# A graph-attention layer with a mixture-of-experts feed-forward: gathers, loads of x and edge loads posted in another order and from other queues

**Profile.** The page is one execution under the profiler, slowest core; times in us unless marked ns, Lnnn a source line. Parts: engine busy times, 40 slices in busy tenths (PEclk is TensorE's granted clock), DMA queues, the critical chain, the costliest instruction groups (busy, mean ns, idle before and its releaser), DMA issues. The chain is left out here.

```text
span 1758.3 us, 43179 instructions
## 1 busy us (share of the span) xinstructions
PE 1411.7 (80%) x11466; PEld 1034.7 (59%) x11466; DVE 1260.5 (72%) x4200; ACT 972.4 (55%) x2704; POOL 932.3 (53%) x994
## 2 busy tenths in 40 slices
PE   5805887878777877778787887798469999999997
PEld 4604665666666666566665666634246767676665
DVE  6526988888889887888888887889925445453544
ACT  3537777767777776777676776538422231313221
POOL 0157777777777777777777777070024232323201
PEclk9957999989989898998999998999779999999999
DMA  6444444444444444444444444072356132213300
GB/s 193 135 113 112 111 107 108 108 108 110 108 109 108 108 110 108 109 110 108 108 110 107 109 110 105 6 239 74 76 147 197 33 83 78 78 45 73 80 0 7
DMA packets 134255, 177.87 MB, mean 101 GB/s; under 512 B 59653, under 2 KB 103408, under 8 KB 133996
## 3 DMA queue, kind: packets, MB, share of 16 engines
q0 software_dynamic: 44352, 120.54, 26.6%
q1 hardware_dynamic: 89196, 55.68, 11.1%
q10 hardware_dynamic: 576, 0.39, 0.1%
HBM read 156.46 MB, written 29.27 MB: 106 GB/s over the span
## 5 line engine op out<-in xcount | busy, mean ns | idle before, releaser
L174 POOL DMA_INDIRECT G<-table,srcs x784 | 756.4, 965 | 259.8 <-issue 192.6
L835 PE MATMUL bank<-x_sb,oh 128*128 128x264 f32 x1968 | 556.8, 432 | 15.5 <-DVE x_sb L1051 14.2
L835 PEld LDWEIGHTS bank<-x_sb,oh 128*128 128x128 f32 x1968 | 394.5, 211 | 105.5 <-issue 32.8
L1051 DVE TENSOR_TENSOR x_sb<-G,bank 128x1024 f32<-128x1024 f32 x246 | 291.9, 1214 | 8.2 <-ACT bank L714 4.5
L1698 ACT ACTIVATE G<-bank,b1s 128x465 f32<-128x465 f32 (+1 forms) x128 | 85.1, 666 | 327.1 <-PE bank L1659 327.1
L746 ACT ACTIVATE dist<-iota_n,drel 128x128 bf16<-128x128 f32 x820 | 248.9, 397 | 0.0
L1627 POOL DMA_INDIRECT out<-ohT,tabs x64 | 67.1, 1049 | 285.6 <-DVE ohT L1755 276.4
L793 PE MATMUL bank<-ident,scm 128*96 128x128 f32 x82 | 26.1, 318 | 155.1 <-ACT scm L708 143.1
L1074 DVE TENSOR_TENSOR acc<-acc,bank 128x264 f32 x246 | 104.9, 426 | 50.8 <-PE bank L835 33.2
L1717 DVE COPY oh<-bank 128x512 f32<-128x512 f32 x32 | 20.7, 686 | 158.0 <-PE bank L1649 158.0
L730 ACT COPY ohT<-bank 128x768 bf16<-128x768 bf16 x164 | 122.8, 802 | 0.9 <-PE bank L804 0.9
(11 more groups left out here) (267 smaller groups left out, 2382.3 us busy)
## 6 DMA issues: line engine op xcount, KB each, us to landing
G<-table,srcs POOLq DMA_INDIRECT x784
acc<-in_L_ffn_w SPq DMA_DIRECT2D x8, 1024.0 KB, 7.5
table<-hrow SPq DMA_DIRECT2D x49, 132.0 KB, 1.8
out<-rows_d SPq DMA_DIRECT2D x1, 6250.0 KB
rows_d<-acc SPq DMA_DIRECT2D x6, 1024.0 KB, 4.8
G<-in_x SPq DMA_DIRECT2D x3, 1664.0 KB, 17.5
w1f<-in_L_ffn_w SPq DMA_DIRECT2D x4, 1024.0 KB, 5.3
w2f<-in_L_ffn_w SPq DMA_DIRECT2D x4, 1024.0 KB, 8.1
```

The lines of the kernel that those rows point to most:

```text
L174: pool.indirect_dma_start(Gf2[:, o:o + ROW], None, table, bass.IndirectOffsetOnAxis(srcs[:, w * SUB + j:w * SUB + j + 1], 0)).then_inc(s_g ...
L835: mm = pe.matmul(bAG[(r + u) % 2][:, 0:ROW], oh[:, r % 2, j, :], W[:, j * ROW:(j + 1) * ROW], start=(s == 0), stop=(s == SUB - 1))
L1051: dve.tensor_tensor(W4[:, u * SUB:(u + 1) * SUB].rearrange("p s h g -> p (s h) g")[:, :, 0:HC], g, e.unsqueeze(2).to_broadcast([P, SUB * H ...
```

**Starting point.**

| what | value |
|---|---|
| median of 3 runs (lowest, highest) | 1764.86 us (1756.38, 1765.22) |
| the profiled execution: time, span | 1760.07 us, 1758.3 us |
| granted TensorE clock, mean over the span | 0.918 |
| first turn on TensorE in the first part, start | 14.67 us |
| last of the 49 tiles copied by ScalarE (L352), start | 85.42 us |
| step from tile to tile where nothing waits (L352 at 47.81 and at 48.95) | 1.14 us |
| first sign of the second part (ScalarE's post of the bias load), start | 106.04 us |
| GpSimd busy, 400 to 600 us | 151.87 of 200 us |
| VectorE, TensorE busy, 400 to 600 us | 173.50, 157.96 of 200 us |

**Reference program.**

```python
x = x + gat(layernorm(x), edge_index)          # 6250 nodes, 100000 edges
x = x + ffn(layernorm(x))                      # 8 experts, 256 -> 1024 -> 256
# gat:
h = (x @ W).reshape(N, 8, 32)
alpha = leaky_relu(a_src[src] + a_dst[dst], 0.2)
ex = exp(alpha - segment_max(alpha, dst)[dst])
attn = ex / (segment_sum(ex, dst)[dst] + 1e-16)
out = segment_sum(h[src] * attn[:, :, None], dst)
out = layernorm(elu(out + bias + x)) * ln_scale + ln_bias
```

**Modification.** GpSimd gathers nothing ahead of the barrier (`PRE` from 3 to 0). Of the loads of x, SyncE keeps the first; ScalarE posts the other five and the tail on its own queue, one behind the other, ahead of its first copy of W. VectorE waits for a chunk of x only where it comes to that chunk's first statistics, and ScalarE's square roots for the chunks stand up to two tiles earlier. In the second part SyncE posts `landed` for a group of three windows first and loads the edges behind it, in those groups in which the ring isn't full; the copy of part of x to HBM comes after that.

```diff
-        PRE = UN
+        PRE = 0
...
-            DEV = [2, 8, 16, 23, 31]
+            DEV = [2, 7, 14, 22, 30]
...
+            def load_x(eng, i):
+                t0, t1 = chunks[i][0], min(chunks[i][1], NB - 1)
+                eng.dma_start(x_sb[:, t0:t1, :], x[t0 * P:t1 * P, :].rearrange("(t p) d -> p t d", p=P)).then_inc(s_x[i], 16)
...
-                load_x(0)
-                sp.wait_ge(s_w, 48)
-                load_x(1)
-                load_x(2)
+                load_x(sp, 0)
                 for t in range(NB):
                     sp.wait_ge(s_hr, t + 1)
                     sp.dma_start(table[t * P:(t + 1) * P, :], hrow[:, t % 4, :]).then_inc(s_tab[t % 4], 16)
-                    if t in (2, 10, 18):
-                        load_x(3 + t // 8)
-                    if t == 18:
-                        sp.wait_ge(s_tail0, 1)
-                        sp.dma_start(x_sb[0:TAIL, NB - 1, :], x[(NB - 1) * P:N, :]).then_inc(s_x[XCH], 16)
...
                 act.wait_ge(s_w, 48)
+                for i in range(1, XCH):
+                    load_x(act, i)
+                act.wait_ge(s_tail0, 1)
+                act.dma_start(x_sb[0:TAIL, NB - 1, :], x[(NB - 1) * P:N, :]).then_inc(s_x[XCH], 16)
                 for k in range(KD):
                     act.copy(Wx[:, k, 0:ROW].rearrange("p (h g) -> p h g", g=GC)[:, :, 0:HC],
...
                     nxt = list(range(*chunks[i + 1])) if i + 1 < XCH else []
-                    if nxt:
-                        dve.wait_ge(s_x[i + 1], 16)
...
                             if nxt:
+                                if nxt[0] == chunks[i + 1][0]:
+                                    dve.wait_ge(s_x[i + 1], 16)
                                 stats(nxt.pop(0))
...
-                    while loaded < last:
-                        load_edges(loaded)
-                        loaded += 1
-                    if g == 0:
-                        sp.wait_ge(d_tab, 13)
-                        sp.dma_start(aside.rearrange("(t p) d -> p t d", p=P), x_sb[:, AW:NB, :]).then_inc(s_bias, 16)
+                    first_round = UN * (g + 1) + AHEAD <= RING
...
+                    if not first_round:
+                        load_ahead()
                     for w in range(UN * g, min(NWIN, UN * (g + 1))):
                         sp.wait_ge(s_g[w % GS], 16 * SUB * (w // GS + 1))
                         own(sp, landed)
...
+                    if first_round:
+                        load_ahead()
+                    if g == 0:
+                        sp.wait_ge(d_tab, 13)
+                        sp.dma_start(aside.rearrange("(t p) d -> p t d", p=P), x_sb[:, AW:NB, :]).then_inc(s_bias, 16)
```

More of the change, by code:

```diff
@@ L264, in _ @@
                 sp.dma_start(Ws, W.rearrange("(k p) d -> p k d", p=P)).then_inc(s_w, 16)
-                def load_x(i):
-                    t0, t1 = chunks[i][0], min(chunks[i][1], NB - 1)
-                    sp.dma_start(x_sb[:, t0:t1, :], x[t0 * P:t1 * P, :].rearrange("(t p) d -> p t d", p=P)).then_inc(s_x[i], 16)
-                load_x(0)
-                sp.wait_ge(s_w, 48)
-                load_x(1)
-                load_x(2)
+                load_x(sp, 0)
                 for t in range(NB):
@@ L655, in _, with load_ahead @@
                 for g in range(NG6):
-                    last = min(NBATCH, 5 * g + 6 if UN * (g + 1) + AHEAD <= RING else g + LEAD + 1)
-                    while loaded < last:
-                        load_edges(loaded)
-                        loaded += 1
-                    if g == 0:
-                        sp.wait_ge(d_tab, 13)
-                        sp.dma_start(aside.rearrange("(t p) d -> p t d", p=P), x_sb[:, AW:NB, :]).then_inc(s_bias, 16)
+                    first_round = UN * (g + 1) + AHEAD <= RING
+                    last = min(NBATCH, 5 * g + 6 if first_round else g + LEAD + 1)
+                    def load_ahead():
+                        nonlocal loaded
+                        while loaded < last:
+                            load_edges(loaded)
+                            loaded += 1
+                    if not first_round:
+                        load_ahead()
                     for w in range(UN * g, min(NWIN, UN * (g + 1))):
```

**Estimate beforehand.** GpSimd's stream of gathers was taken to bound the kernel. Stops removed less the later start (14.6 - 3.6 = 11 us) plus 3 us from the first part gave 14 us less: 1751 us, between 1742 and 1762.

**Effect.** The edit hardly moved the run time (-0.31%).

The kernel takes 1754.99 us after the change (median of 16 runs, 1752.41 to 1758.35) and 1760.69 us before it (16 runs, 1755.25 to 1765.55). The ratio is 0.9969, with a 95% interval of 0.9959 to 0.9978: faster by 0.3%, some 5.7 us. The profiled executions stand at 1757.50 and 1760.07 us, 2.6 us apart.

What follows compares the result with a forecast made beforehand.

Steps and rivals of the forecast that it cites:

- GpSimd's stream of gathers sets the end: Second part: 784 gathers follow each other every 1.26 us, 988 us in all; the time moves by what this stream moves.
- The barrier is paid ahead of the stream: Before the gathers: the 3.5 us barrier stop leaves the stream, which starts near 91.5 us, 3.6 later, with the first part unchanged.
- The second stop goes: Gathers, while SyncE posts 18 edge loads before reporting a window: with the report first, the 11.1 us stop disappears.
- gains 3 us net: First part, filling the table: net gain of 3 us, between a loss of 4 and a gain of 9.
- less waiting behind loads of x: First part: most of ScalarE's 11.3 us wait for table stores and VectorE's 9.1 us for x goes; they partly overlap.
- ScalarE held by its own posts: Start of first part: five loads of x hold ScalarE some 8 to 12 us, delaying the first turn by 6 to 9.
- the 56 us expected: First part: with stores alone on their queue, 49 tiles at 1.14 us take 56 us, where 71 were taken.
- The feared case: First part: ScalarE held 17 us or more, table stores late, end some 15 us later; kernel about 1769 us.
- Sum, 14 us: Whole kernel: 11 us from the stops plus 3 us from the first part, 0.8% faster.
- a change within 0.5%: Whole kernel: outcome given chance 0.23, beside 0.72 for faster by over 0.5% and 0.05 for slower.

**Why the prediction was partly right.**

The main cause of the small gain is that a new stop took the place of the old one. With the new order in SyncE's program the gathers no longer stop before the 17th, but they stop for 11.2 us before the 49th. SyncE tells GpSimd when gathered windows have arrived and when one of the 12 windows of the ring is free again, and it also posts the loads of edges. The change put 12 of its first 18 edge loads behind the first report, so SyncE stood idle from 94.4 to 108.2 us while no window had arrived, and then issued 39 posts from 127.4 to 160.1 us ahead of the report of the first free window. With SyncE's old order put back and everything else of the change kept, the kernel takes 1745.1 us instead of 1755.0, and no gather stops; with the new order and the edges of two batches instead of three to five loaded per group of three windows it takes 1746.8 us.

Point by point:

- *GpSimd's stream of gathers sets the end.* Right. In all six traces, before, after and of four variants, the first gather and the last are 993.5 to 994.9 us apart when the stops over 0.30 us are taken off (after: 1095.2 - 89.4 - 10.9 = 994.9), and 659.5 to 660.6 us follow the start of the last gather. The prediction had 988 us for the stream; it needs some 6 us more, with the change and without it.
- *The barrier is paid ahead of the stream, which then starts near 91.5 us with the first part as it was, 88.5 us with the gain expected there.* Nearly right: 89.39 us, and 90.40 us with the loads of x back on SyncE's queue.
- *The second stop goes, 11.1 us.* This is the step that failed. The stop, in which SyncE posted 18 edge loads before its first report, went from its place, and one of 10.9 us over the usual gap came in 32 gathers later. The prediction looked at the report that comes first and not at where the 18 posts and those behind them would go. They could have been laid beside the stream: a post of an edge load takes some 0.8 us with what stands between two of them (14.62 us for 18 before the change), the gathers of three windows last 12 x 1.26 = 15.1 us, and the 15 posts that fall on them take 12 us of it. SyncE had too little room to catch up what it missed while it waited for the first windows. Some 4 us of the new stop may belong to the copy of part of x to HBM, which the change moved between the first two groups' reports and under which the second group took 8.1 us to be reported instead of 4.0; no run moved it alone. A consequence: with no gathers ahead of the barrier the old order has no such stop any more, since the 18 posts then run while the first windows are gathered. The run with the old order and the rest of the change shows that.
- *The first part, which puts 49 tiles of nodes into the table, gains 3 us net: less waiting behind loads of x, and ScalarE held by its own posts.* Measured: the last tile is copied 0.2 us earlier, and with the loads back on SyncE's queue the first gather starts 1.0 us later, so the separate queue as a whole brings that much. The mechanism was right in both terms, the sizes were off. The tiles ran in 60.1 us instead of 70.8 (from the first turn to the last copy), close to the 56 us expected plus filling. But ScalarE stood 13.2 us in its posts where 8 to 12 were estimated, and TensorE's first turn came 10.4 us later where 6 to 9 were estimated. The feared case, a hold of 17 us with late table stores, did not come: the waits for stored rows were 0.9 us. Where the same posts were spread over the first part, the first gather came 9.0 us earlier and the kernel took 1747.8 us.
- *Sum, 14 us: 11 from the stops and 3 from the first part.* By the trace 2.6 us, by the medians 5.7 us; the gain expected was more than twice the gain measured, and a change within 0.5%, which is what came, had been given 0.23. The time lies only 4 us above the forecast of 1751 us, and that is luck: the forecast took 14 us off a median of 3 runs (1764.86 us), and over 16 runs the kernel before stands 4.2 us lower, which made up for half of the 8.3 us of gain that were missing. The range of 1742 to 1762 us holds the time before as well, so that the time fell into it says little for the mechanism.

What stays open: the two traces account for 2.6 of the 5.7 us. The profiled execution after the change lies 2.5 us above the median of its 16 runs, and the one before 0.6 us below its own, so the rest is inside what one execution varies by, and no row shows where it lies. The old order together with the spread posts was not run.

**What to carry to other kernels.**

When one engine both reports progress and posts transfers, count its posts against the time between two reports, and put the posts into the stretch where nothing can be reported yet; here moving a report ahead moved the stall to a later report behind the same posts. Here a queue of its own freed the stores (waits of 0.9 instead of 11.3 us), but the engine that posted five large loads in a row stood in them, so the posts belong on an engine that has nothing due, or spread between its work. A stop that is taken away should be followed to the next place where the same engine is late, before its length is counted as a gain.

**What the runs showed of the hardware.**

Posting was not always short. In the changed kernel the first two loads that ScalarE posted (0.75 and 1.25 MB) took 0.98 us together; the five took 11.27 us, with single posts from 0.39 to 3.79 us, and the small tail behind them 1.89 us. With the same loads spread over the first part no post took over 0.85 us. In the trace before, four loads of up to 1.6 MB that SyncE posted in a row behind the last edges took 17.11 us in the same manner. What both have in common is that several large loads were still under way on the queue when the next was posted; how much of them it takes was not measured.

The Trainium skill, DMA: Bandwidth & Descriptors, section "Issuing engines are not separate DMA queues", says that starting transfers from several engines saves only the sequencer's time to start them, "which is usually small relative to the DMA itself". Here the trace differs on the last point: ScalarE stood 13.2 us in its posts, where the large loads among these landed 6.1 to 13.7 us after their posts, and this set the start of the first part.
